# A recommendation tower on one core: the loop over chunks written out as eight bodies, constants in place of registers

### Which function is being tuned?

```python
e = jnp.stack([tbl_f[ids[:, f]] for f in range(39)], axis=1)   # 1024 x 39 x 16
x0 = xk = e
for W in (f0, f1, f2):                                          # 128 outputs each
    z = jnp.einsum('bfd,bgd->bfgd', x0, xk).reshape(b, f * g, d)
    xk = jnp.einsum('bpd,pm->bmd', z, W)
    outs.append(xk)
z = jnp.sum(jnp.concatenate(outs, axis=1), axis=-1)
h = jnp.concatenate([z, dense_ctx], axis=1)
h = jnp.maximum(h @ W_top1 + b_top1, 0.0)
h = jnp.maximum(h @ W_top2 + b_top2, 0.0)
y = h @ W_top3
```

### What was edited?

All eight chunks are written out for each engine. The loop, the class that carries "register times a plus b", and the helpers that turn it into a register value are gone; each count and each offset is a Python integer.

```diff
-class Linear:
-    def __init__(self, register, times, plus):
-        self.register, self.times, self.plus = register, times, plus
...
-def value(x):
-    return x if isinstance(x, int) else x.register * x.times + x.plus
...
         def wait(eng, semaphore, count):
-            if not (isinstance(count, int) and count <= 0):
-                eng.wait_ge(semaphore, value(count))
-
-        def worked_out(eng, count):
-            return count if isinstance(count, int) else eng.snap(eng.to_reg(value(count)))
+            if not (count <= 0):
+                eng.wait_ge(semaphore, count)
 
         def chunks(eng, body, end):
-            body(0)
-            body(1)
-            with eng.Fori(0, LASTC - 3) as before_c:
-                body(Linear(before_c, 1, 2))
-            body(LASTC - 1)
-            body(LASTC)
+            for c in range(CHUNKS):
+                body(c)
             if end:
                 end()
...
-                stored = worked_out(sp, 16 * (c + 1))
-                used = 0 if first_group(c, g) else worked_out(sp, T1 * group(*before(c, g)) + hi)
+                stored = 16 * (c + 1)
+                used = 0 if first_group(c, g) else T1 * group(*before(c, g)) + hi
...
-                        pe.wait_ge(scaled, value(ACTS * n + BY_ACT.index(old) + 1))
+                        pe.wait_ge(scaled, ACTS * n + BY_ACT.index(old) + 1)
```

More of the change, by code:

```diff
@@ L221, in is_last @@
         def is_last(c, g):
-            return isinstance(c, int) and c == LASTC and g == GRP - 1
+            return c == LASTC and g == GRP - 1
         def group(c, g):
@@ L234, in before @@
             return (c, g - 1) if g else (c - 1, GRP - 1)
[L236 to L241, removed]
         def top_use(c, k):
@@ L267, in rows_of @@
         def rows_of(c):
-            return (emb_1, ids_1) if isinstance(c, int) and c == 1 else (emb, ids_sb)
+            return (emb_1, ids_1) if c == 1 else (emb, ids_sb)
         def wait_gathered(eng, c):
-            if isinstance(c, int) and c == 1:
+            if c == 1:
                 eng.wait_ge(gathered_1, 16 * F)
             else:
-                eng.wait_ge(gathered, 16 * F if isinstance(c, int) and c == 0 else value(16 * F * c))
+                eng.wait_ge(gathered, 16 * F if c == 0 else 16 * F * c)
         def has_second_next(c):
-            return isinstance(c, Linear) or c + 2 < CHUNKS
+            return c + 2 < CHUNKS
         block = ctx.enter_context(nc.Block())
@@ L311, in load_ids @@
             def load_ids(c):
-                wait_gathered(sp, 0 if isinstance(c, int) and c == 2 else c - 1)
-                sp.dma_start(ids_sb[:], AP(tensor=ids.tensor, offset=value(P * F * c),
+                wait_gathered(sp, 0 if c == 2 else c - 1)
+                sp.dma_start(ids_sb[:], AP(tensor=ids.tensor, offset=P * F * c,
                                            ap=[[F, P], [1, F]])).then_inc(ids_in, 16)
             def first_group(c, g):
-                return isinstance(c, int) and c == 0 and g == 0
+                return c == 0 and g == 0
             def load_pair_b(c, g, part):
                 lo, hi = PARTS[part]
-                base = value((c * GRP + g) * (2 * F * N) + lo * N)
-                stored = worked_out(sp, 16 * (c + 1))
-                used = 0 if first_group(c, g) else worked_out(sp, T1 * group(*before(c, g)) + hi)
+                base = (c * GRP + g) * (2 * F * N) + lo * N
+                stored = 16 * (c + 1)
+                used = 0 if first_group(c, g) else T1 * group(*before(c, g)) + hi
                 for copy in range(2):
@@ L336, in load_pair_a @@
             def load_pair_a(c, g):
-                base = value((c * GRP + g) * (2 * F * N))
-                stored = worked_out(sp, 16 * (c + 1))
-                used = 0 if first_group(c, g) else worked_out(sp, T1 * group(c, g))
+                base = (c * GRP + g) * (2 * F * N)
+                stored = 16 * (c + 1)
+                used = 0 if first_group(c, g) else T1 * group(c, g)
                 sp.wait_ge(x0_stored[g][0], stored)
@@ L358, in store_x0 @@
                 for copy in range(2):
-                    sp.dma_start(AP(tensor=x0_twice.tensor, offset=value(base + copy * (F * N)),
+                    sp.dma_start(AP(tensor=x0_twice.tensor, offset=base + copy * (F * N),
                                     ap=[[D, P // GRP], [N, F], [1, D]]),
@@ L363, in load_x0R @@
             def load_x0R(c, h):
-                first = isinstance(c, int) and c == 0
+                first = c == 0
                 done = 2 * (2 * (c - 1) + h + 1)
                 sums, scales, diags = (0, 0, 0) if first else (
-                    worked_out(sp, each * done) for each in (SUMS * UG, ACTS * UG, J))
-                base = value(c * (P * D * F) + h * (U // HALVES * J * D * F))
-                stored = worked_out(sp, 16 * (c + 1))
+                    each * done for each in (SUMS * UG, ACTS * UG, J))
+                base = c * (P * D * F) + h * (U // HALVES * J * D * F)
+                stored = 16 * (c + 1)
                 sp.wait_ge(rows_stored, stored)
@@ L395, in body @@
                 for g in range(GRP):
-                    if g == GRP - 2 and not (isinstance(c, int) and c == LASTC):
+                    if g == GRP - 2 and not (c == LASTC):
                         wait_gathered(sp, c + 1)
@@ L402, in body @@
                             load_ids(c + 2)
-                    if g == 0 and not (isinstance(c, int) and c == 0):
+                    if g == 0 and not (c == 0):
                         load_x0R(c, 1)
                     two_on = after(*after(c, g))
-                    if not (isinstance(two_on[0], int) and two_on[0] >= CHUNKS):
+                    if not (two_on[0] >= CHUNKS):
                         load_pairs(*two_on)
-                    if g == GRP - 2 and not (isinstance(c, int) and c == LASTC):
+                    if g == GRP - 2 and not (c == LASTC):
                         load_x0R(c + 1, 0)
@@ L422, in gather_waits @@
             def gather_waits(c):
-                if isinstance(c, int) and c == 1:
+                if c == 1:
                     pool.wait_ge(ids_1_in, 16)
-                elif isinstance(c, int) and c == 0:
+                elif c == 0:
                     pool.wait_ge(ids_in, 16)
                 else:
-                    pool.wait_ge(ids_in, value(16 * c))
+                    pool.wait_ge(ids_in, 16 * c)
                     for g in range(GRP):
                         for copy in range(2):
-                            pool.wait_ge(x0_stored[g][copy], value(16 * c))
-                    pool.wait_ge(emb_copied, value(c))
+                            pool.wait_ge(x0_stored[g][copy], 16 * c)
+                    pool.wait_ge(emb_copied, c)
             def gather(c, fields):
@@ L440, in gather @@
                                             bass.IndirectOffsetOnAxis(ap=index[:, f:f + 1], axis=0)
-                                            ).then_inc(gathered_1 if isinstance(c, int) and c == 1 else gathered, 16)
+                                            ).then_inc(gathered_1 if c == 1 else gathered, 16)
             def join(c, g, u):
@@ L446, in join @@
                 blocks = scaled_y[:, u % 2]
-                pool.wait_ge(scaled, value(ACTS * n + 3))
+                pool.wait_ge(scaled, ACTS * n + 3)
                 pool.tensor_tensor(blocks[:, 1], blocks[:, 1], blocks[:, 2], ALU.add).then_inc(joined, 1)
-                pool.wait_ge(scaled, value(ACTS * n + 4))
-                pool.wait_ge(joined, value(JOINS * n + 1))
+                pool.wait_ge(scaled, ACTS * n + 4)
+                pool.wait_ge(joined, JOINS * n + 1)
                 pool.tensor_tensor(blocks[:, 1], blocks[:, 1], blocks[:, 3], ALU.add).then_inc(joined, 1)
-                pool.wait_ge(summed, value(SUMS * (n + 1)))
-                pool.wait_ge(joined, value(JOINS * n + 2))
+                pool.wait_ge(summed, SUMS * (n + 1))
+                pool.wait_ge(joined, JOINS * n + 2)
                 pool.tensor_tensor(blocks[:, 1], blocks[:, 1], sum_y[:, u % 2], ALU.add).then_inc(joined, 1)
-                pool.wait_ge(joined, value(JOINS * n + 3))
+                pool.wait_ge(joined, JOINS * n + 3)
                 pool.tensor_tensor(blocks[:, 1, 0:2], blocks[:, 1, 0:2], blocks[:, 1, 2:4], ALU.add).then_inc(joined, 1)
@@ L462, in join @@
                     gather_waits(c + 2)
-                pool.wait_ge(joined, value(JOINS * n + 4))
+                pool.wait_ge(joined, JOINS * n + 4)
                 wait(pool, cross_summed, UG * (group(c, g) - 1))
@@ L481, in body @@
                         of = c + 1
-                        first = isinstance(c, int) and c == 0
+                        first = c == 0
                         done = PER_UNIT * i + (BEFORE_FIRST if first else PER_UNIT * (U - GATHERS_FROM))
-                        there = not isinstance(c, int) or c < LASTC
+                        there = c < LASTC
```

(100 more changed lines are left out.)

### What did one profiled run look like?

How to read it: one execution, slowest core, us unless ns; L and a number is a source line. 1 busy time by engine, 2 the same in 40 slices (tenths; PEclk the granted TensorE clock), 3 DMA queues, 4 the chain that set the end, 5 groups by cost and what they waited for, 6 DMA issues and landing times.

```text
span 1377.5 us, 24853 instructions
## 1 busy us (share of the span) xinstructions
PE 1277.9 (93%) x5816; PEld 1007.8 (73%) x5816; DVE 1179.0 (86%) x3485; ACT 862.3 (63%) x2765; POOL 1053.6 (76%) x958
## 2 busy tenths in 40 slices
PE   0089999999999999999989999999999999999997
PEld 0067777887768777887768877688777877788786
DVE  1279999889998899888988899888999789988981
ACT  1146776558665676656766577665876577665772
POOL 7768788886889868887788868888688876654562
PEclk9999999999999999999999999999999999999999
DMA  9541312214221331214221142121421231211000
GB/s 250 144 105 59 67 61 64 59 52 64 58 63 39 69 77 58 64 33 66 63 66 53 40 77 64 45 60 52 87 60 38 59 64 63 61 50 48 9 1 1
DMA packets 135667, 86.53 MB, mean 63 GB/s; under 512 B 107750, under 2 KB 116304, under 8 KB 135434
## 3 DMA queue, kind: packets, MB, share of 16 engines
q1 hardware_dynamic: 124360, 79.66, 22.1%
q0 software_dynamic: 9984, 2.58, 2.2%
q10 hardware_dynamic: 1168, 2.56, 0.6%
HBM read 77.09 MB, written 10.79 MB: 64 GB/s over the span
## 4 chain that ended last, share of the span: by engine, by line
PE 62%; POOL 12%; DVE 11%; issue 7%; ACT 5%; DMA 2%; DVEq 0%; POOLq 0%; SPq 0%; ACTq 0%
PE p_y L878 15%; PE p_y L880 14%; PE p_y L879 14%; DVE sum_y L581 7%; POOL emb L439 5%; PE p_top L795 5%; ACT scaled_y L656 4%; PE p_cross L784 3%; PE p_x L856 3%; PE p_x L858 3%; PE p_x L857 3%; DVE prod L532 2%; POOL scaled_y L453 2%; POOL scaled_y L457 2%; PE p_top L819 1%
## 5 line engine op out<-in xcount | busy, mean ns | idle before, releaser
L656 ACT ACTIVATE scaled_y<-p_y,x0R 128x128 f32<-128x128 f32 x2048 | 582.8, 377 | 239.7 <-PE p_y L880 221.5
L581 DVE SCALAR_TENSOR_TENSOR sum_y<-p_y,x0R,sum_y 128x128 f32<-128x128 f32 x2432 | 670.5, 338 | 55.9 <-PE p_y L880 55.3
L878 PE MATMUL p_y<-w_high,x_high 128*128 128x512 f32 (+1 forms) x1280 | 554.7, 433 | 23.5 <-DVE sum_y L581 9.3
L880 PE MATMUL p_y<-w_high,x_low 128*128 128x512 f32 (+1 forms) x1280 | 500.6, 391 | 0.0
L879 PE MATMUL p_y<-w_low,x_high 128*128 128x512 f32 (+1 forms) x1280 | 500.5, 391 | 0.0
L439 POOL DMA_INDIRECT emb<-in_tbl,ids_sb x273 | 283.7, 1039 | 78.5 <-issue 64.4
L878 PEld LDWEIGHTS p_y<-w_high,x_high 128*128 128x128 f32 x1280 | 241.9, 189 | 130.9 <-DVE sum_y L581 58.5
L880 PEld LDWEIGHTS p_y<-w_high,x_low 128*128 128x128 f32 x1280 | 241.7, 189 | 53.5
L879 PEld LDWEIGHTS p_y<-w_low,x_high 128*128 128x128 f32 x1280 | 243.3, 190 | 45.9 <-issue 0.6
L634 ACT ACTIVATE prod_high<-prod 117x512 fp32r<-117x512 f32 x224 | 143.4, 640 | 200.4 <-DVE prod L532 194.4
L457 POOL TENSOR_TENSOR scaled_y<-scaled_y,sum_y 128x512 f32<-128x512 f32 x128 | 194.7, 1521 | 49.3 <-DVE sum_y L581 40.9
(11 more groups left out here) (51 smaller groups left out, 764.7 us busy)
## 6 DMA issues: line engine op xcount, KB each, us to landing
pair_b<-x_twice SPq DMA_DIRECT2D x64, 702.0 KB
pair_a<-x_twice SPq DMA_DIRECT2D x32, 234.0 KB
pair_b<-x_twice SPq DMA_DIRECT2D x32, 234.0 KB
x_twice<-emb SPq DMA_DIRECT2D x64, 78.0 KB, 3.9
emb<-in_tbl,ids_sb POOLq DMA_INDIRECT x273
x_rows<-emb_df ACTq DMA_DIRECT2D x8, 312.0 KB, 3.9
x0R<-x_rows SPq DMA_DIRECT2D x16, 156.0 KB, 6.1
f_fg<-in_L_rec_f SPq DMA_DIRECT2D x2, 760.5 KB
```

What stands on the lines that cost most here:

```text
L581: dve.scalar_tensor_tensor(sum_y[:, u % 2, i, :], p_y[k % YBANKS][:, i * P:(i + 1) * P], x0R[:, UG * g + u, f:f + 1], scaled_y[:, u % 2, 0 ...
L656: last = act.activation(scaled_y[:, u % 2, a, i, :], p_y[k % YBANKS][:, i * P:(i + 1) * P], ACT.Copy, scale=x0R[:, UG * g + u, BF * b + i: ...
L878: pe.matmul(bank, x1_high[:, g % 2, columns], high, start=True, stop=False)
L880: pe.matmul(bank, x1_low[:, g % 2, columns], high, start=False, stop=True).then_inc(y_ready, 1)
```

### How long did it take before?

| | |
|---|---|
| median of 3 runs | 1376.13 us (1373.21 to 1380.68) |
| the profiled execution | 1379.4 us, span in the trace 1377.5 us |
| mean granted TensorE clock | 0.99 |
| TensorE busy | 1277.9 us |
| VectorE busy | 1179.0 us, 86% |
| GpSimd busy | 1053.6 us, 76% |
| ScalarE busy | 862.3 us, 63% |
| instructions executed | 24,853 |
| instruction queues | q8 0.92 MB, q14 0.81 MB |

### What did the forecast say?

The prediction took TensorE as the bound, busy 93% of the span. Four bodies of 160.6 us without the jump gaps end 7.7 us earlier: 1376.1 - 7.7 = 1368.4 us, predicted as 1368.5 us, range 1362 to 1375.

### What happened to the run time?

Change in run time: -0.41%.

| | before | after |
|---|---|---|
| median of 20 runs | 1376.58 us (1369.31 to 1380.68) | 1370.87 us (1366.18 to 1374.68) |
| the profiled execution | 1379.4 us, span 1377.5 us | 1371.91 us, span 1370.1 us |
| instructions executed | 24,853 | 21,403 |

The ratio of after to before is 0.9959, with a 95% interval of 0.9946 to 0.9973: 0.27% to 0.54% faster, 5.7 us by the medians.

What follows compares the result with a forecast made beforehand.

Steps and rivals of the forecast that it cites:

- The change takes away the three jumps, and with them 8.15 us: At TensorE's three jumps back in the loop: idle gaps of 2.98, 2.55 and 2.62 us vanish, 8.15 us in all.
- TensorE rests almost only where a body ends: In the loop's four bodies: TensorE, busy 93% of the span, is idle almost only at the end of a body.
- The loop's passes are fetched anyway, so the traffic should stay: On the instruction queues: 1.73 MB for 24,853 instructions, about 70 bytes each executed, should stay though the program grows.
- Registers cost nothing on this path: In TensorE's bodies: chunk 1 with constants and the first loop pass without its gap both take 160.6 us.
- Only TensorE's gaps count, not the jumps of the other engines: At the loop's jumps: TensorE sets the time, and only its gaps, 8.15 us, were counted as saved.
- The slower start is made up: After a gap: clock near 0.55 for some 6 us, made up by shorter waits for VectorE; last pass 160.75 us.
- The sum: Whole kernel: four bodies of 160.6 us end 7.7 us earlier, the rest stays; 1376.1 - 7.7 = 1368.4 us.
- The way to slower: In the four bodies: late fetching stalls TensorE, say five times 2.7 us each, about 1422 us; slower by over 0.5%: 0.06.

### Why the prediction held, and which of its steps did not

**Main cause.** The kernel before lost its time because, when TensorE jumped back at the end of the loop body, the code of the body was no longer at hand and had to be fetched again; TensorE stood still for 2.98, 2.55 and 2.62 us at the three jumps. This was shown by moving the unchanged loop by 58 instructions, with harmless waits in an idle stretch ahead of it. The gaps were gone, the queue that carries TensorE's code (q8) moved 30 packets instead of 56, and the kernel took 1372.2 us against 1377.5 us, ratio 0.9956, the same as the whole change (0.9959). Writing the loop out is one way of getting rid of the fetch, not the only one. Each of the next seven paragraphs opens with a step of the prediction, or with its sum.

**The change takes away the three jumps, and with them 8.15 us.** The place of the loss was right, and its size in the profiled execution; the mechanism was half right. The gaps went, and the four bodies together became 7.84 us shorter. But the jumps as such cost little: with TensorE alone looping over chunks 1 to 6, five jumps back over a body of the same 1,690 instructions left no gap, and the kernel took 1371.6 us. With three short jumps added to the kernel after, each over a few instructions, it took 1369.7 us. The statement that TensorE rests almost only where a body ends was too strong: its listed waits in the four bodies add up to 13.9 us, of which 8.15 were at the jumps.

**The loop's passes are fetched anyway, so the traffic should stay.** This step failed. The first half held for the kernel before, but there it was the loss itself, and it need not be so: with TensorE looping over six chunks its code took only 0.29 MB, because the passes were not fetched again. The second half took the average of 70 bytes for each executed instruction as a rule. Written out, the kernel moved 0.75 + 0.61 = 1.36 MB of instructions, not 1.73. The packets of the kernel before were the hint: TensorE's program there is 30 packets long, and 56 were fetched.

**Registers cost nothing on this path.** Right. With the loop only moved, 24,911 instructions were executed and its four bodies took 160.5 to 160.8 us, as with constants.

**Only TensorE's gaps count, not the jumps of the other engines.** Right for a kernel in which TensorE has no gap: with VectorE still stalled 6.6 us at its three jumps, the moved loop was as fast as the written-out one. The other engines did not cause TensorE's gaps either: with TensorE looping where it looped before and the other four written out, the gaps were 2.77, 2.98 and 2.59 us. That kernel took 1374.4 us against 1377.5, with a ratio of 0.9991 whose interval (0.9972 to 1.0009) includes no difference. Whether the other engines' jumps make TensorE's gaps dearer is open.

**The slower start is made up.** Right for the profiled execution, where the last pass of the loop took 160.75 us in spite of 6.8 us, from 876.3 us on, at a granted clock of 0.5 (1.2 GHz instead of 2.4). TensorE's waits for VectorE in the four bodies were 2.0 us there and 8.5 us without the gaps. Over 23 executions of the kernel before, those with a mean granted clock of 0.991 or less (10 of them) have a median of 1380.6 us, and those with 0.993 or more (12) one of 1375.2 us. So longer executions go with a lower mean clock; which makes which was not separated.

**The sum.** 7.7 us were forecast and 5.7 measured (interval 3.7 to 7.4). The term that was too large is the 8.15 us of gaps, taken as a measure of the typical execution. The two profiled executions differ by 7.5 us, but that of before was 2.8 us above its own median and that of after 1.0 above its own: 7.5 - 2.8 + 1.0 = 5.7. Whether the gaps are shorter in other executions no trace shows. The 0.8 us given back in chunk 6, a part of those 7.5, was not in the sum either. The measured 1370.9 us lies within the range of 1362 to 1375, and 2.4 us above the forecast of 1368.5.

**The way to slower** (straight code not fetched ahead in time, and TensorE stalled by it) did not come: in the four middle bodies of the kernel after, no wait without a cause is listed for TensorE.

**What is held, and what a jump costs.** Packets on q8 are of 16 KB, 46 of them for the 11,845 instructions of the written-out program. The Trainium skill's page "Runtime: NRT & Kernel Launch", in "Instruction fetch mechanics", says that code is refilled in blocks of 16 KiB, or 256 instructions, that TensorE's instruction memory has room for 2,048, and that a taken branch to a target outside the current window of two pages waits for a fetch. The packets here agree with the block and the gaps with the wait. The window of two pages does not fit: in the moved loop and in the one of six passes, TensorE jumped back over 1,690 instructions, more than six blocks, with no gap and no packet. A body of 3,375 instructions, in the kernel with two bodies in each pass, left a gap of 3.25 us at its one jump. For the branch itself, the trace has 207 to 239 ns on TensorE when it is taken and its target is at hand, and 76 to 83 ns when it falls through. The Trainium skill's page "Advanced Engine Details and Errata", in "Control Flow Timing", gives about 108 ns for a compare-and-branch, which neither record here shows.

**What stays open.** Why 58 instructions decide it is not shown. Counted from the first record that the trace has of TensorE, the loop began 171 instructions past a multiple of 256 in the two kernels with three gaps, and 229 past one in the two without. A body of 1,690 instructions, 6.6 blocks of 256, touches seven or eight blocks as its start falls, and one block less may be what made it stay. But from a block boundary at that first record both starts would make it eight, and where the real boundaries lie is not in the trace. Only these two places were tried.

### What carries over to other kernels?

Look for a gap with no cause at the first instruction of a loop body, on the engine that sets the time, together with a packet count on its instruction queue well above the program's size (here 56 packets against 30). In this kernel that was code being fetched again. Before unrolling, see whether the body is small enough to be held, and whether a few instructions ahead of the loop keep it at hand; a slightly shorter body may do the same, which was not tried. If it is too large, more work in each pass cuts the gaps in number: with two bodies in each pass one gap was left of three. The loop's register arithmetic needed no cure here, nor did VectorE's own stalls once TensorE had no gaps. Half a per cent must be judged by many executions, not by one profile.

### What did the runs show of the hardware that was not expected?

- The same loop with the same three jumps, moved by 58 instructions: the taken branches' own records were 3,351 to 3,787 ns long before and 207 to 239 ns after, and 26 packets of 16 KB went away (56 to 30).
- TensorE held a body of 1,690 instructions over six passes, with no packet on q8 between 364.9 and 1195.9 us and 18 in all, fewer than for the same work written out (46).
- VectorE stalled 2.1 to 2.5 us without a cause after each jump of its own, in every run in which it jumped. With TensorE free of gaps, this cost nothing that the times show.
